# Rotary tables computed on the chip in a prologue, in place of a load of ready-made tables

### What does this kernel compute?

```python
def rope_cos_sin(seq_len, dim, dtype):
    pos = jnp.arange(seq_len, dtype=jnp.float32)[:, None]
    freqs = jnp.exp(-jnp.arange(0, dim, 2, dtype=jnp.float32) * (math.log(ROPE_THETA) / dim))
    ang = pos * freqs
    cos = jnp.concatenate([jnp.cos(ang), jnp.cos(ang)], axis=-1)
    sin = jnp.concatenate([jnp.sin(ang), jnp.sin(ang)], axis=-1)
...
q = q * cos + rotate_half(q) * sin      # 32 heads of 128
k = k * cos + rotate_half(k) * sin      # 8 heads of 128
scores = jnp.einsum('bhqd,bhkd->bhqk', q, k) / math.sqrt(D)    # causal softmax, then times v, then Wo
...
xn = _layernorm(x, axis=-1)
s = _L0_attn_ref(xn, Wq, Wk, Wv, Wo)
g = _silu(_L0_ffn_ref(xn, A, B, Wr))    # top-2 of 4 rank-16 experts
x = x + s * g
```

### What does the change do?

The host no longer passes the two tables but a row of positions, 0 to 2047, copied to 128 partitions, and three more columns of constants. The kernel makes pi from an arctangent and the frequencies from a logarithm and an exponential; multiplies the positions by both; takes the remainder of whole turns by a cast to int32 and back; takes the sine and cosine of a quarter of the angle with two activations; and doubles the angle twice by products, into the same bf16 tile `trig_sb`. The tiles of this work are f32 of 128 x 2048 and end before the first tile of the main program, with a barrier behind them. The load of the positions goes over SyncE, without a cast.

```diff
--- before.py
+++ after.py
@@ -179,8 +179,8 @@
     a_in = nc.dram_tensor("a_blk", [128, 2048], F32, kind="ExternalInput")
     bc_in = nc.dram_tensor("bcat", [64, 4096], F32, kind="ExternalInput")
     cn_in = nc.dram_tensor("consts", [128, 576], F32, kind="ExternalInput")
-    cf_in = nc.dram_tensor("cf32", [128, 8], F32, kind="ExternalInput")
-    tg_in = nc.dram_tensor("trig", [128, 4096], F32, kind="ExternalInput")
+    cf_in = nc.dram_tensor("cf32", [128, 12], F32, kind="ExternalInput")
+    tg_in = nc.dram_tensor("trow", [128, 2048], F32, kind="ExternalInput")
     outT = nc.dram_tensor("outT", [H, S], F32, kind="ExternalOutput")
     skind = "ExternalOutput" if debug else "Internal"
     QTs = nc.dram_tensor("QTs", [NQH * D, S], BF16, kind=skind)
@@ -198,7 +198,7 @@
     st = ExitStack()
 
     const_sb = st.enter_context(nc.sbuf_tensor("const_sb", [128, 576], BF16))
-    cf_sb = st.enter_context(nc.sbuf_tensor("cf_sb", [128, 8], F32))
+    cf_sb = st.enter_context(nc.sbuf_tensor("cf_sb", [128, 12], F32))
     trig_sb = st.enter_context(nc.sbuf_tensor("trig_sb", [128, 4096], BF16))
     wr_sb = st.enter_context(nc.sbuf_tensor("wr_sb", [128, 128], BF16))
     at_sb = st.enter_context(nc.sbuf_tensor("at_sb", [128, 2048], BF16))
@@ -214,6 +214,9 @@
     INVH_c = cf_sb[0:1, 4:5]
     NEG1_c = cf_sb[0:1, 5:6]
     NEGBIG_c = cf_sb[:, 6:7]
+    DMOD_c = cf_sb[:, 7:8]
+    C1E4_c = cf_sb[:, 8:9]
+    ONE_c = cf_sb[:, 9:10]
 
     ident = const_sb[:, 0:128]
     prot = const_sb[:, 128:256]
@@ -223,11 +226,87 @@
     ones_row = const_sb[0:1, 448:576]
 
     sch.dma("gd", "c0", lambda g, o=const_sb[:], i=cn_in.ap(): g.dma_start(o, i), writes=[b_const])
-    sch.dma("gd", "c1", lambda g, o=trig_sb[:], i=tg_in.ap(): g.dma_start(o, i), writes=[b_trig])
+
     sch.dma("gd", "c2", lambda g, o=wr_sb[:], i=wr_in.ap(): g.dma_start(o, i), writes=[b_wr])
     sch.dma("gd", "c3", lambda g, o=at_sb[:], i=a_in.ap(): g.dma_start(o, i), writes=[b_at])
     b_cf = _Buf("cf")
     sch.dma("sy", "c5", lambda s, o=cf_sb[:], i=cf_in.ap(): s.dma_start(o, i), writes=[b_cf])
+
+    with ExitStack() as ptr:
+        trow_sb = ptr.enter_context(nc.sbuf_tensor("trow_sb", [128, S], F32))
+        ang_sb = ptr.enter_context(nc.sbuf_tensor("ang_sb", [128, S], F32))
+        qi_sb = ptr.enter_context(nc.sbuf_tensor("qi_sb", [128, S], mybir.dt.int32))
+        red_sb = ptr.enter_context(nc.sbuf_tensor("red_sb", [128, S], F32))
+        u_sb = ptr.enter_context(nc.sbuf_tensor("u_sb", [128, S], F32))
+        su_sb = ptr.enter_context(nc.sbuf_tensor("su_sb", [128, S], F32))
+        cu_sb = ptr.enter_context(nc.sbuf_tensor("cu_sb", [128, S], F32))
+        pic_sb = ptr.enter_context(nc.sbuf_tensor("pic_sb", [128, 8], F32))
+        b_trow = _Buf("trow"); b_ang = _Buf("ang"); b_qi = _Buf("qi"); b_red = _Buf("red")
+        b_u = _Buf("u"); b_su = _Buf("su"); b_cu = _Buf("cu"); b_pic = _Buf("pic")
+        sch.dma("sy", "c1", lambda s, o=trow_sb[:], i=tg_in.ap(): s.dma_start(o, i), writes=[b_trow])
+        PI4 = pic_sb[:, 0:1]; PI = pic_sb[:, 1:2]; TWOPI = pic_sb[:, 2:3]
+        I2PI = pic_sb[:, 3:4]; LNC = pic_sb[:, 4:5]; ECOL = pic_sb[:, 5:6]
+        FREQ = pic_sb[:, 6:7]; PIH = pic_sb[:, 7:8]
+        sch.op("sc", lambda s, o=PI4, i=ONE_c: s.activation(o, i, AF.Arctan),
+               reads=[b_cf], writes=[b_pic])
+        sch.op("ve", lambda v, o=PI, i=PI4: v.tensor_scalar(o, i, 4.0, None, ALU.mult),
+               reads=[b_pic], writes=[b_pic])
+        sch.op("ve", lambda v, o=TWOPI, i=PI: v.tensor_scalar(o, i, 2.0, None, ALU.mult),
+               reads=[b_pic], writes=[b_pic])
+        sch.op("ve", lambda v, o=PIH, i=PI: v.tensor_scalar(o, i, 0.5, None, ALU.mult),
+               reads=[b_pic], writes=[b_pic])
+        sch.op("ve", lambda v, o=I2PI, i=TWOPI: v.reciprocal(o, i),
+               reads=[b_pic], writes=[b_pic])
+        sch.op("sc", lambda s, o=LNC, i=C1E4_c: s.activation(o, i, AF.Ln),
+               reads=[b_cf], writes=[b_pic])
+        sch.op("ve", lambda v, o=ECOL, a=DMOD_c, bb=LNC: v.tensor_tensor(o, a, bb, ALU.mult),
+               reads=[b_cf, b_pic], writes=[b_pic])
+        sch.op("ve", lambda v, o=ECOL, i=ECOL: v.tensor_scalar(o, i, -0.015625, None, ALU.mult),
+               reads=[b_pic], writes=[b_pic])
+        sch.op("sc", lambda s, o=FREQ, i=ECOL: s.activation(o, i, AF.Exp),
+               reads=[b_pic], writes=[b_pic])
+        sch.op("ve", lambda v, o=ang_sb[:], i=trow_sb[:], s1=FREQ:
+               v.tensor_scalar(o, i, s1, None, ALU.mult),
+               reads=[b_trow, b_pic], writes=[b_ang])
+        sch.op("ve", lambda v, o=ang_sb[:], i=ang_sb[:], s1=I2PI:
+               v.tensor_scalar(o, i, s1, None, ALU.mult),
+               reads=[b_ang, b_pic], writes=[b_ang])
+        sch.op("ve", lambda v, o=qi_sb[:], i=ang_sb[:]: v.tensor_copy(o, i),
+               reads=[b_ang], writes=[b_qi])
+        sch.op("ve", lambda v, o=red_sb[:], i=qi_sb[:]: v.tensor_copy(o, i),
+               reads=[b_qi], writes=[b_red])
+        sch.op("ve", lambda v, o=red_sb[:], a=ang_sb[:], bb=red_sb[:]:
+               v.tensor_tensor(o, a, bb, ALU.subtract),
+               reads=[b_ang, b_red], writes=[b_red])
+        sch.op("ve", lambda v, o=u_sb[:], i=red_sb[:], s1=PIH:
+               v.tensor_scalar(o, i, s1, None, ALU.mult),
+               reads=[b_red, b_pic], writes=[b_u])
+        sch.op("sc", lambda s, o=su_sb[:], i=u_sb[:]: s.activation(o, i, AF.Sin),
+               reads=[b_u], writes=[b_su])
+        sch.op("ve", lambda v, o=u_sb[:], i=u_sb[:], s1=PIH:
+               v.tensor_scalar(o, i, s1, None, ALU.add),
+               reads=[b_u, b_pic], writes=[b_u])
+        sch.op("sc", lambda s, o=cu_sb[:], i=u_sb[:]: s.activation(o, i, AF.Sin),
+               reads=[b_u], writes=[b_cu])
+        sch.op("ve", lambda v, o=u_sb[:], a=su_sb[:], bb=cu_sb[:]:
+               v.tensor_tensor(o, a, bb, ALU.mult), reads=[b_su, b_cu], writes=[b_u])
+        sch.op("ve", lambda v, o=u_sb[:], i=u_sb[:]:
+               v.tensor_scalar(o, i, 2.0, None, ALU.mult), reads=[b_u], writes=[b_u])
+        sch.op("ve", lambda v, o=su_sb[:], a=su_sb[:], bb=su_sb[:]:
+               v.tensor_tensor(o, a, bb, ALU.mult), reads=[b_su], writes=[b_su])
+        sch.op("ve", lambda v, o=cu_sb[:], i=su_sb[:]:
+               v.tensor_scalar(o, i, -2.0, 1.0, ALU.mult, ALU.add),
+               reads=[b_su], writes=[b_cu])
+        sch.op("ve", lambda v, o=su_sb[:], a=u_sb[:], bb=cu_sb[:]:
+               v.tensor_tensor(o, a, bb, ALU.mult), reads=[b_u, b_cu], writes=[b_su])
+        sch.op("ve", lambda v, o=trig_sb[:, 2048:2048 + S], i=su_sb[:]:
+               v.tensor_scalar(o, i, 2.0, None, ALU.mult), reads=[b_su], writes=[b_trig])
+        sch.op("ve", lambda v, o=u_sb[:], a=u_sb[:], bb=u_sb[:]:
+               v.tensor_tensor(o, a, bb, ALU.mult), reads=[b_u], writes=[b_u])
+        sch.op("ve", lambda v, o=trig_sb[:, 0:S], i=u_sb[:]:
+               v.tensor_scalar(o, i, -2.0, 1.0, ALU.mult, ALU.add),
+               reads=[b_u], writes=[b_trig])
+    sch.barrier()
 
     with ExitStack() as p1:
         xnT = p1.enter_context(nc.sbuf_tensor("xnT", [128, NHB * CH], BF16))
@@ -865,7 +944,7 @@
         e4[e, e * 16:(e + 1) * 16] = 4.0
     consts[:, 384:448] = e4
     consts[:, 448:576] = 1.0
-    cf32 = np.zeros((128, 8), f32)
+    cf32 = np.zeros((128, 12), f32)
     cf32[:, 0] = 1e-5
     cf32[:, 1] = -0.5
     cf32[:, 2] = 1.0 / math.sqrt(128.0)
@@ -873,18 +952,13 @@
     cf32[:, 4] = 1.0 / 4096.0
     cf32[:, 5] = -1.0
     cf32[:, 6] = -1e9
-
-    freqs = np.exp(-np.arange(0, 128, 2, dtype=f32) * (math.log(10000.0) / 128)).astype(f32)
-    ang = np.arange(S, dtype=f32)[:, None] * freqs[None, :]
-    cosT = np.cos(ang).T.astype(f32)
-    sinT = np.sin(ang).T.astype(f32)
-    trig = np.zeros((128, 4096), f32)
-    trig[0:64, 0:S] = cosT
-    trig[64:128, 0:S] = cosT
-    trig[0:64, 2048:2048 + S] = sinT
-    trig[64:128, 2048:2048 + S] = sinT
+    cf32[:, 7] = np.arange(128, dtype=f32) % 64
+    cf32[:, 8] = 10000.0
+    cf32[:, 9] = 1.0
+
+    trow = np.broadcast_to(np.arange(S, dtype=f32), (128, S)).copy()
     return dict(Wblk=Wblk, Wo_blk=Wo_blk, wr_blk=wr_blk, a_blk=a_blk,
-                bcat=bcat, consts=consts, cf32=cf32, trig=trig)
+                bcat=bcat, consts=consts, cf32=cf32, trow=trow)
 
 
 def kernel(L0_attn_hidden_states, L0_attn_Wq, L0_attn_Wk, L0_attn_Wv, L0_attn_Wo,
```

### Where does the old version spend its time?

How to read it: one execution, slowest core, us unless ns; L and a number is a source line. 1 busy time by engine, 2 the same in 40 slices (tenths; PEclk the granted TensorE clock), 3 DMA queues, 4 the chain that set the end, 5 groups by cost and what they waited for, 6 DMA issues and landing times.

```text
span 4031.0 us, 41601 instructions; the slowest of 8 cores (4013.2 to 4031.0 us)
## 1 busy us (share of the span) xinstructions
PE 3531.5 (88%) x15444; PEld 1379.7 (34%) x15444; DVE 772.9 (19%) x1622; ACT 1218.1 (30%) x1480; POOL 97.9 (2%) x153
## 2 busy tenths in 40 slices
PE   3688999995789999995888888878888999999998
PEld 1233444442334444441222212212222444444443
DVE  3300111114310111111222122222221111111111
ACT  2101111112101111114777767777775000000000
POOL 1000000000000000000000000000000000000000
PEclk7799999997799999997888888888989999999999
DMA  8532444563532444432000000010000434343432
GB/s 80 79 66 39 94 94 94 102 104 42 80 74 41 93 94 93 94 77 66 27 14 24 15 23 24 11 29 24 14 16 32 118 101 119 100 119 100 120 100 79
DMA packets 163301, 273.41 MB, mean 68 GB/s; under 512 B 106336, under 2 KB 122848, under 8 KB 142432
## 3 DMA queue, kind: packets, MB, share of 16 engines
q0 software_dynamic: 84880, 153.28, 24.7%
q1 hardware_dynamic: 78224, 117.47, 8.2%
HBM read 365.27 MB, written 58.72 MB: 105 GB/s over the span
## 4 chain that ended last, share of the span: by engine, by line
PE 81%; ACT 10%; issue 4%; DMA 3%; DVE 2%; SPq 0%; ACTq 0%; DVEq 0%; POOL 0%; POOLq 0%
PE sqp L524 28%; PE stp L800 22%; PE denrb L716 7%; PE otp L707 7%; PE svp L382 6%; PE ptp L669 6%; ACT pt L685 3%; ACT pt L678 2%; DMA xsq<-xT 2%; PE prp L286 2%; ACT recf L739 1%; ACT xsq L277 1%; DMA qt<-QTs 1%; PE dlp L807 1%; PE rotp L534 1%
## 5 line engine op out<-in xcount | busy, mean ns | idle before, releaser
L524 PE MATMUL sqp<-xnT,wg 128*128 128x512 bf16 x5120 | 1122.0, 380 | 3.3 <-DVE mid_sb L501 3.3
L800 PE MATMUL stp<-OTr,wo 128*128 128x512 bf16 x4096 | 897.7, 380 | 2.2 <-DVE OTr L752 2.2
L524 PEld LDWEIGHTS sqp<-xnT,wg 128*128 128x128 bf16 x5120 | 501.5, 98 | 610.9 <-issue 10.6
L800 PEld LDWEIGHTS stp<-OTr,wo 128*128 128x128 bf16 x4096 | 396.1, 98 | 499.3 <-issue 32.6
L669 PE MATMUL ptp<-qt,ktg 128*128 128x512 bf16 (+3 forms) x1280 | 342.2, 379 | 165.0 <-DMA qt<-QTs 59.7
L678 ACT ACTIVATE pt<-ptp,cf_sb 128x1024 bf16<-128x1024 f32 x384 | 438.4, 1194 | 122.0 <-PE ptp L669 121.0
L707 PE MATMUL otp<-pt,vg 128*128 128x512 bf16 (+3 forms) x1280 | 385.1, 386 | 10.7 <-DVE pt L693 9.8
L527 ACT CAST qraw<-sqp 128x1024 bf16<-128x1024 f32 x80 | 81.0, 1012 | 1028.9 <-PE sqp L524 994.6
L716 PE MATMUL denrb<-pt,const_sb 128*1 128x512 bf16 (+3 forms) x1280 | 369.2, 372 | 0.0
L685 ACT ACTIVATE pt<-ptp,cf_sb 128x512 bf16<-128x512 f32 (+3 forms) x512 | 295.2, 614 | 131.6 <-PE ptp L669 107.1
L811 ACT ACTIVATE gt<-dlp 128x1024 bf16<-128x1024 f32 x64 | 65.5, 1024 | 844.9 <-PE dlp L807 844.9
(11 more groups left out here) (75 smaller groups left out, 1224.5 us busy)
## 6 DMA issues: line engine op xcount, KB each, us to landing
wg<-Wblk POOLq DMA_DIRECT2D x96, 1024.0 KB, 9.0
wo<-Wo_blk POOLq DMA_DIRECT2D x32, 1024.0 KB, 9.7
xt<-xT SPq DMA_DIRECT2D x32, 1024.0 KB, 8.7
outT<-outst SPq DMA_DIRECT2D x64, 512.0 KB, 4.0
xsq<-xT POOLq DMA_DIRECT2D x16, 1024.0 KB, 16.2
QTs<-qsp SPq DMA_DIRECT2D x64, 256.0 KB, 5.8
qt<-QTs SPq DMA_DIRECT2D x128, 128.0 KB, 2.4
Vs<-vstag SPq DMA_DIRECT2D x16, 256.0 KB, 5.3
```

The lines of the kernel that those rows point to most:

```text
L524: t.matmul(o, l, r, start=st, stop=sp),
L800: t.matmul(o, l, r, start=st, stop=sp),
```

### How fast was the old version?

| what | value |
|---|---|
| time, median of 3 runs | 4042.2 us (4038.0 to 4051.7) |
| the profiled execution's own time | 4032.6 us |
| its span, slowest core | 4031.0 us |
| PE busy | 3531.5 us (88%) |
| ACT busy | 1218.1 us (30%) |
| DVE busy | 772.9 us (19%) |
| POOL busy | 97.9 us (2%) |
| mean granted TensorE clock, cores 0 to 7 | 0.927 to 0.930 |

### What happened to the run time?

New time over old: 1.0052, so slower.

The changed kernel takes 0.52% longer than the kernel before: the ratio is 1.0052, with a 95% interval of 1.0040 to 1.0063. The median was 4067.7 us, against 4046.7 us for the kernel before in the same series. On a time before of 4042 us the ratio is 21 us (16 to 25). The two profiled executions lie further apart, 4067.7 us against 4032.6 us, because the one shown of before was among its fastest; the ratio rests on many executions, the traces are used for where the time goes.

What follows compares the result with a forecast made beforehand. TensorE was taken to bound nearly everything after the start. Prologue to 45 to 56 us plus some 18 us for x gave 63 to 74 us, not 36.2: plus 27 to 38 us, low end favoured; 4071 us, range 4056 to 4086.

Steps and rivals of the forecast that it cites:

- The direction and the mechanism: At the start, the barrier puts the whole computation ahead of the x loads: plus 27 to 38 us; slower 0.92.
- the end of the prologue: Positions near 13 us, then VectorE, two sines, one table load and gaps: computation ends at 45 to 56 us.
- VectorE's 15 operations: In the prologue, 15 dependent operations of 128x2048 were to take 25 to 36 us.
- the gaps: Idle time between operations of the prologue, put at about 2 us.
- The ten one-source operations: In the prologue, the operations with one tensor were to take between about 1.3 and 2.4 us each.
- the five with two tensors: In the prologue, operations with two f32 tensors were to cost 2.3 to 2.45 us each.
- The load of x: Behind the prologue, the first x load lands some 18 us later, at 63 to 74 us in place of 36.2.
- Nothing behind it can win that back: After the first x load, no later stage recovers the delay of 27 to 38 us.
- buys only room in the queue: At the start, dropping the load of the ready-made tables gains only queue room, since they were far from late.
- The way to a time that isn't slower: Quick positions, one-source operations and x load keep the delay to 15 us or less; with luck 4052 us.

Runs made afterwards that it cites:

- the barrier alone: The kernel before, table load kept, with only a barrier put between the loads of constants and the first x load: ratio 1.0000 (0.9985 to 1.0014).

### Why the kernel became slower, and where the prediction was right

The main cause of the slowdown is order. The barrier behind the prologue keeps GpSimd from issuing the first three loads of x until the rotary tables are finished, at 41.9 us in place of 3.8 us, and nothing can start without x. The first squaring of x moved from 36.7 to 61.9 us in the mean of the cores, and the kernel took 0.52% longer, some 21 us. With the same arithmetic done in pieces while TensorE worked on V, and no barrier, the kernel took 0.9984 of the time before (0.9960 to 1.0008). With the load of the ready-made tables only moved behind the x loads it took 0.9985, so the arithmetic itself adds nothing that the total can show. Its two intervals leave room for some 11 us, the V stage of that trace was 3.7 us longer, and the changed kernel lies 27 us above 0.9985. With only the x loads issued first and the barrier no longer counting them, the squaring was back at 39.5 us.

The shift of 25.2 us splits in three, by the start of the first squaring in these kernels:
- Minus 7.1 us (29.6 us with the arithmetic moved away, against 36.7 us): 5.8 us because the load of the ready-made tables no longer stands ahead of x, and 1.3 us because no activation table is loaded between the landing of x and its squaring. In the changed kernel those 1.3 us come back at the logarithm. Moving only the load of the tables behind x gave 6.5 us.
- Plus 9.9 us: the arithmetic takes longer than the x loads that it could run beside (39.5 us with the x loads first, against 29.6 us).
- Plus 22.4 us: the x loads don't run beside it at all (61.9 against 39.5 us).

Point by point:
- The direction and the mechanism were right: the prediction had the barrier put the whole computation ahead of the x loads, and forecast plus 29 us (4071 us, in a range of 4056 to 4086 us). The median was 4067.7 us, and the ratio means 21 us, so the size was somewhat too large.
- The term that was over-sized was the end of the prologue, put at 45 to 56 us; on the slowest core it was 41.0 us, 4 us under the low end. The positions had landed at 10.4 us, not 13; VectorE's 15 operations took 24.0 us, not 25 to 36; the gaps came to 1.4 us, not 2. The ten one-source operations took 1.23 to 1.29 us each, at the lower bound or just under it, the five with two tensors 2.29 us, at the low end of 2.3 to 2.45 us. Why the positions came sooner than the old tables is open: they went over another queue and without a cast. Lighter traffic doesn't explain it, since with the x loads issued 1.7 us behind them they took 7.1 us in the mean of the cores, and 7.5 us without.
- The load of x, put at 18 us from the end of the prologue to its landing, was under-sized: on the slowest core the issue came 0.9 us after the last table operation and the landing 20.5 us after the issue (15.7 to 26.6 us over the cores, 21.4 us in the mean). It took that with nothing ahead of it in the queue. That it is long because three loads share the DMA engines was the prediction's reading and wasn't tried with one load alone. The two errors partly offset each other, which was luck.
- "Nothing behind it can win that back" held. The arithmetic done twice moved the squaring by another 30.1 us and the mean span of the cores by another 30.5 us. The 26.8 us at the first V matmul come from one execution of each kernel; over all executions that count, the mean span rose by 23.1 us and the time of the slowest core by 21 us. What the difference of 4 to 6 us is stays open.
- That dropping the table load "buys only room in the queue" was right, and that room was worth some 6 us at the start. The sum needed no term for it, since it built the new start up from zero.
- The way to a time that isn't slower asked for positions by 9 us, one-source operations of 1.2 us and an x load landing 12 us after its issue. The positions landed 10.4 us in on the slowest core and before 9 us on four of the eight, the operations came near to 1.2 us, and the x load needed 15.7 us on the quickest core.
- The Trainium skill, "VectorE: DVE Perf Modes", section "Mode 2×_2P — use both read ports for one tensor", says that a one-source f32 operation in SBUF gives two results a cycle and a two-source one can't. The trace agrees: 1.23 to 1.29 us against 2.29 us for 128x2048. Had all fifteen run at the slower rate, the prologue would have ended about 10 us later, by an estimate from these durations (ten times 2.29 less 1.25).
- The Trainium skill, "ScalarE: Activation LUTs", section "What ACT_TABLE_LOAD costs", gives some 1.28 us for a table load and 1.38 us more for a drain. This trace shows the 1.28 us; between the operation that released the Sin load and that load there are 0.1 us, and the sine follows at once, so no drain is seen. ScalarE had stood idle for 11.07 us before it; what a load behind a busy ScalarE costs, these rows don't show.

### What carries over to other kernels?

Ask of a prologue what it keeps from being issued, not how busy it makes an engine: 25 us of VectorE work, with two sines a chain of 30 us, made the kernel 21 us slower behind a barrier, and under a matmul stage where VectorE was idle it cost some 4 us in the trace and nothing that the total shows. Issue the loads that the first stage needs ahead of everything else, and let barriers leave them out; loads that are used late belong behind them in the queue (6.5 us at the first squaring here, and 0.15% of the time, whose interval just reaches zero). When tiles are freed for reuse, the barrier that makes this safe also stops the queues that only issue DMAs, and what it costs is what would have run beside the stretch ahead of it: 5 us of start behind loads that kept the DMA engines busy anyway, 22 us behind arithmetic.

### What did the runs show of the hardware that was not expected?

The first x load's time from issue to landing depended on the core when it was issued behind the barrier: it took 15.7 to 26.6 us on the eight cores, and the squaring started between 55.3 and 67.9 us. With the three x loads issued at 3.25 us and no table load ahead of them it started between 28.8 and 30.2 us on all eight. With the barrier alone, and its x loads issued near 18 us, it started between 34.7 and 45.5 us. What spreads the cores wasn't tried.

The squaring of x ran under the table that the sine had loaded, with no load of its own, and the load came only at the logarithm (74.3 us). The first squaring of the kernel before had one of 1.28 us in front of it, and its logarithm none.

A VectorE operation on 128x256 took 0.29 to 0.43 us and on 128x2048 1.23 to 2.29 us: eight small pieces of an operation cost 2.3 to 3.4 us against 1.2 to 2.3 us for the large one, and were still the cheaper form, since they had something to run beside.
